# Summing edge groups into node rows: a PSUM accumulator addressed by the slot's tile in place of an SBUF accumulator

## The edit

The node sums now accumulate in PSUM over all slots: 256 columns of each of the ten tiles in banks 0 to 4, the nine other columns of all tiles in bank 7. Six matmuls with zeros open these banks and six close them; a slot multiplies its one-hot twice, into the tile's 256 columns and into its nine. The one-hots come from one VectorE comparison each, in ten buffers in place of three, the first ten of them and the first three of thirteen scaling units ahead of VectorE's last message. ScalarE's part, VectorE's additions and GpSimd's clearing of `acc` go. The tiles' numbers are loaded one slot ahead in unrolled code. The self loop and the division read PSUM and go pair by pair. The transposes and the constant rows move to other banks.

```diff
@@ -37,6 +37,8 @@
 PAD = 1 << 14
 TABS = 7
 RH_CUTS = (0, 9, 19, 29, QC - 2)
+HOTS = 10
+UNITS = (0, 3, 6, 9, 12, 15, 19, 22, 25, 29, 32, 36, QC - 2, QC)
 HQ = H * QC // 2
 BIG = 1.0e30
...
 
         RH = arena[:, 0:QC * SUMW].rearrange("p (q w) -> p q w", q=QC)
-        acc = blk[0:PR, 0:T * SUMW].rearrange("p (t w) -> p t w", t=T)
+        acc = blk[0:PR, 0:T * HID].rearrange("p (t w) -> p t w", t=T)
         XL2 = blk[0:PR, T * SUMW:T * (SUMW + XLW)].rearrange("p (t w) -> p t w", t=T)
...
@@ -215,13 +217,17 @@
                       for i in range(2))
         xr1 = flat(XR[:, :, :])
         right = xr1[0:1, 0:2 * HQ + 1]
-        hot = xr1[:, 170:170 + 3 * PR].rearrange("p (k n) -> p k n", k=3)
+        hot = arena[:, QC * SUMW:QC * SUMW + HOTS * PR].rearrange("p (k n) -> p k n", k=HOTS)
         FG, MF = (xr1[:, a:a + 2 * HQ].rearrange("p (h q) -> p h q", h=H) for a in (545, 713))
+        zeros = arena[0:1, QC * SUMW + HOTS * PR:QC * SUMW + HOTS * PR + 512]
         opens = uns[:, 0, :]
         b2r = [flat(TAB[0:3, :, :])[:, 0:512].bitcast(f32), flat(oo[0:3, :, :])]
         gbc = blk[0:PR, 5250:5250 + D]
 
-        ps = [ctx.enter_context(nc.psum_tensor(f"ps{i}", [128, 512], f32)) for i in range(8)]
+        psum = ctx.enter_context(nc.psum_tensor("psum", [128, 8 * 512], f32))
+        ps = [psum[:, 512 * i:512 * i + 512] for i in range(8)]
+        node_sums = psum[0:PR, 0:T * HID].rearrange("p (t w) -> p t w", t=T)
+        node_extra = ps[7][0:PR, 0:T * (SUMW - HID)].rearrange("p (t w) -> p t w", t=T)
 
 
...
@@ -283,6 +289,11 @@
 
         step_of = lambda n: next(u for u in range(QC) if n in mix_groups(u))
         NORM_STEPS = [step_of(8 * b + 7) + 1 for b in range(NB)]
+
+        def column_of(slot, tile):
+
+            return nc.s_assert_within(tile * (QC - 1) + slot, 0, T * QC - 1, skip_runtime_bounds_check_because=
+                                      "tile t takes the slots from (its first chunk) + t up to (the next tile's) + t")
 
         def alone(eng, s, value):
...
                 sp.dma_start(xin[:, t % 2, :], x[rows, :]).then_inc(x_here[t % 2], 16)
 
-            sp.wait_ge(slot_dve, 3 + 27)
+            sp.wait_ge(slot_pe, 3 + 27)
             for t in range(2):
...
                 for j in range(G):
                     g.indirect_dma_start(XL[:, r, j, :], None, xl_tab[:, :],
                                          bass.IndirectOffsetOnAxis(TAB[:, q, j:j + 1], 0)).then_inc(xl_here[r], 16)
-            pool.wait_ge(g_pe, T)
-            pool.wait_ge(mix_pe, GROUPS)
-            g.memset(acc, 0.0).then_inc(acc_zero, 1)
-
             def store_x2(t):
...
@@ -692,17 +699,6 @@
                 if u + 2 < QC:
                     weigh(u + 2, u + 2)
 
-            act.wait_ge(ngm_ready, 1)
-            with act.Fori(0, SLOTS // 3) as i:
-                for k in range(3):
-                    s = 3 * i + k
-                    t0 = act.value_load(slot_i[0:1, bass.ds(s, 1)], min_val=0, max_val=T - 1)
-                    at_slot = nc.s_assert_within(t0 * (QC - 1) + s, 0, T * QC - 1, skip_runtime_bounds_check_because=
-                                                 "tile t takes the slots from (its first chunk) + t up to (the next tile's) + t")
-                    alone(act, slot_pe, 3 + s - 2)
-                    a.activation(hot[:, k, :], cols[:, 0:PR], ACT.Abs, scale=-1.0, bias=ngm[:, bass.ds(at_slot, 1)]).then_inc(apart, 1)
-                    act.wait_ge(apart, s + 1)
-                    a.activation(hot[:, k, :], hot[:, k, :], ACT.Relu, scale=-1.0, bias=ones[:, 0:1]).then_inc(hot_ready, 1)
             act.wait_ge(ssq_sum, 1)
             a.activation(rq[:, :], rq[:, :], ACT.Sqrt).then_inc(nq_act, 1)
...
                 for h in range(2):
                     act.wait_ge(cb_pe, 2 * e + h + 1)
-                    a.copy(cbc[:, 1 - e, 512 * h:512 * h + 512], ps[6 + h][0:PR, :]).then_inc(cb_act, 1)
+                    a.copy(cbc[:, 1 - e, 512 * h:512 * h + 512], ps[(7, 4)[h]][0:PR, :]).then_inc(cb_act, 1)
 
             def deviation(t):
...
@@ -1044,6 +1038,50 @@
                 TT(FG, MR[:, :, :], seg, ALU.subtract).then_inc(shift_ready, 1)
                 at.add(TT(MF, seg, opens[:, None, :].to_broadcast([128, H, QC]), ALU.mult))
 
+            def tile_of(s):
+                return dve.value_load(slot_i[0:1, s:s + 1], min_val=0, max_val=T - 1)
+
+            def hot_rows(s, tile):
+                if s >= HOTS:
+                    dve.wait_ge(slot_pe, 3 + s - HOTS + 1)
+                TT(hot[:, s % HOTS, :], cols[:, 0:PR], ngm[:, bass.ds(column_of(s, tile), 1)].to_broadcast([128, PR]),
+                   ALU.is_equal).then_inc(hot_ready, 1)
+
+            by_chunk = lambda ap: ap.rearrange("p h q -> p q h")
+            FQ = by_chunk(FG)
+            r4 = RH[:, :, 0:HID].rearrange("p q (h d) -> p q h d", h=H)
+
+            def extra_columns(a, z):
+                w = slice(a, z)
+                TT(RH[:, w, HID:HID + H], DN[:, w, :], FQ[:, w], ALU.mult)
+                v.tensor_copy(RH[:, w, HID + H:HID + 2 * H], by_chunk(MF)[:, w])
+                v.tensor_copy(RH[:, w, SUMW - 1], opens[:, w])
+
+            def scale_unit(i):
+                a, z = UNITS[i], UNITS[i + 1]
+                if a == 0:
+                    dve.wait_ge(factor_act, 1)
+                    at.wait()
+                for k in range(4):
+                    if a <= RH_CUTS[k] < z:
+                        dve.wait_ge(o_here[k], 16)
+                if a in RH_CUTS[:4]:
+                    extra_columns(a, RH_CUTS[RH_CUTS.index(a) + 1] + (2 if a == RH_CUTS[3] else 0))
+                if z == QC:
+                    dve.wait_ge(o_ready, 2 + QC)
+                TT(r4[:, a:z], r4[:, a:z], FQ[:, a:z, :, None].to_broadcast([128, z - a, H, DH]), ALU.mult).then_inc(rh_ready, 1)
+
+            def hots_ahead():
+                dve.wait_ge(ngm_ready, 1)
+                dve.wait_ge(scores, QC)
+                v.memset(zeros, 0.0).then_inc(zero_row, 1)
+                tile = tile_of(0)
+                for s in range(HOTS):
+                    ahead = tile_of(s + 1)
+                    hot_rows(s, tile)
+                    tile = ahead
+                return tile
+
             score(0, 0, 1)
             score(1, 1, 1)
             message(0, 0)
@@ -1052,6 +1090,9 @@
                     score(u + 2, u + 2, (u + 2) // RING + 1)
                 if u == QC - 2:
                     segment_maxima()
+                    next_tile = hots_ahead()
+                    for i in range(3):
+                        scale_unit(i)
                 if u + 1 < QC:
...
@@ -1066,73 +1107,45 @@
             dve.wait_ge(kq_act, 4 * T)
             TT(rq[:, :], ssq[:, :, 0], ssq[:, :, 1], ALU.add).then_inc(ssq_sum, 1)
 
-            dve.wait_ge(factor_act, 1)
-            dve.wait_ge(sums, QC)
-            at.wait()
-            heads_last = lambda ap: ap.rearrange("p h q -> p q h")
-            FQ = heads_last(FG)
-            r4 = RH[:, :, 0:HID].rearrange("p q (h d) -> p q h d", h=H)
-            TT(RH[:, :, HID:HID + H], DN[:, :, :], FQ, ALU.mult)
-            v.tensor_copy(RH[:, :, HID + H:HID + 2 * H], heads_last(MF))
-            at.add(v.tensor_copy(RH[:, :, SUMW - 1], opens))
-
-            def scale_sums(q, n):
-
-                w = slice(q, q + n)
-                TT(r4[:, w], r4[:, w], FQ[:, w, :, None].to_broadcast([128, n, H, DH]), ALU.mult).then_inc(rh_ready, 1)
-
-            def add_slot(s, k):
-                t0 = dve.value_load(slot_i[0:1, bass.ds(s, 1)], min_val=0, max_val=T - 1)
-                at_t = acc[:, bass.ds(t0, 1), :].rearrange("p a w -> p (a w)")
-                dve.wait_ge(slot_dve, 3 + s)
-                dve.wait_ge(slot_pe, 3 + s + 1)
-                TT(at_t, at_t, ps[k][0:PR, 0:SUMW], ALU.add).then_inc(slot_dve, 1)
-
-            def scale_part(q):
-                for i in range(4):
-                    if q <= RH_CUTS[i] < q + 3:
-                        dve.wait_ge(o_here[i], 16)
-                if q + 3 > QC - 2:
-                    dve.wait_ge(o_ready, 2 + QC)
-                scale_sums(q, 3)
-
-            scale_part(0)
-            scale_part(3)
-            dve.wait_ge(acc_zero, 1)
-            for i in range(SLOTS // 3):
-                if i < QC // 3 - 2:
-                    scale_part(3 * i + 6)
-                for k in range(3):
-                    add_slot(3 * i + k, k)
+            scaled = 3
+            for s in range(HOTS, SLOTS):
+                while scaled < len(UNITS) - 1 and UNITS[scaled] <= s - HOTS + 7:
+                    scale_unit(scaled)
+                    scaled += 1
+                ahead = tile_of(s + 1) if s + 1 < SLOTS else None
+                hot_rows(s, next_tile)
+                next_tile = ahead
 
             dve.wait_ge(nq_act, 1)
             at.link(TS(rq[:, :], rq[:, :], 1e-12, None, ALU.max))
             at.link(v.reciprocal(rq[:, :], rq[:, :]))
-            dve.wait_ge(slot_dve, 3 + SLOTS)
```

(58 more changed lines are left out.)

## What the kernel has to compute

```python
xn = layernorm(x)
# graph attention (4 heads of 64, HID = 256)
xl, xr = (xn_rms @ W_down) @ Wl, (xn_rms @ W_down) @ Wr
e = einsum(leaky(xl[src] + xr[dst]), att)          # E x 4, self loops appended
p = exp(e - segment_max(e, dst)[dst])
denom = segment_sum(p, dst)
out = segment_sum(p / (denom[dst] + 1e-16) * xl[src], dst)   # 1250 x 256
# mixing: Q, K, V projections of xn with normalised rows, global feature sum(K * V)
x2 = x + out @ W_up + Q * global_feat
# feed-forward: a shared expert and one of two routed experts, on layernorm(x2)
return x2 + ffn(layernorm(x2))
```

## The kernel as it stood

| | before |
|---|---|
| time, median of 3 runs | 1306.63 us (1304.97 to 1307.65) |
| the profiled execution's own time | 1310.53 us |
| span of the profile | 1308.7 us |
| busy: PE, PEld, DVE, ACT, POOL | 84%, 46%, 60%, 48%, 45% |
| last message sum ends, first slot matmul, last slot matmul | 801.6, 806.1, 883.2 us |
| first transpose of node rows | 892.6 us |
| granted TensorE clock, 770 to 806.8 us, then 806.8 to 892.6 us | 0.89, then 0.50 |

### One profiled run, no edit

The page is one execution under the profiler, slowest core; times in us unless marked ns, Lnnn a source line. Parts: engine busy times, 40 slices in busy tenths (PEclk is TensorE's granted clock), DMA queues, the critical chain, the costliest instruction groups (busy, mean ns, idle before and its releaser), DMA issues.

```text
span 1308.7 us, 13061 instructions
## 1 busy us (share of the span) xinstructions
PE 1102.3 (84%) x3269; PEld 606.6 (46%) x3269; DVE 780.0 (60%) x1129; ACT 622.1 (48%) x2215; POOL 593.7 (45%) x589
## 2 busy tenths in 40 slices
PE   2599447998988989997799897886999989899995
PEld 1488324444444445444345443332655556444442
DVE  4477367888788888888777974438444451111221
ACT  1333157777797777977689776551100000111110
POOL 4074277777777777777777730000000013222220
PEclk7699768999988989998899897557999989999998
DMA  6556453444434444344895555512233312322221
GB/s 185 161 174 205 147 175 106 126 127 125 124 107 125 127 125 124 109 128 126 269 303 167 175 142 169 181 59 81 105 100 101 100 48 64 110 75 82 81 78 47
DMA packets 78726, 168.96 MB, mean 129 GB/s; under 512 B 24386, under 2 KB 40962, under 8 KB 78663
## 3 DMA queue, kind: packets, MB, share of 16 engines
q0 software_dynamic: 41088, 88.34, 24.4%
q1 hardware_dynamic: 37575, 79.89, 18.4%
HBM read 135.35 MB, written 34.32 MB: 130 GB/s over the span
## 4 chain that ended last, share of the span: by engine, by line
PE 42%; POOL 20%; DVE 12%; issue 11%; DMA 7%; ACTq 3%; ACT 2%; SPq 1%; DVEq 0%; POOLq 0%
PE ps L1285 33%; POOL arena L485 19%; PE ps L1411 5%; DMA arena<-xl_tab,TAB 4%; DVE arena L981 2%; DVE arena L982 2%; DVE sc L983 2%; ACTq L699 2%; POOL XR L482 2%; ACT XR L703 2%; DMA arena<-in_L_mix_W_k_dram 1%; DVE arena L999 1%; PE ps L1504 1%; DMA xnT_d<-WT 1%; DMA arena<-x_d,inv 1%
## 5 line engine op out<-in xcount | busy, mean ns | idle before, releaser
L485 POOL DMA_INDIRECT arena<-xl_tab,TAB x420 | 429.3, 1022 | 128.0 <-issue 125.6
L1411 PE MATMUL ps<-WT,blk 128*125 128x512 f32 x960 | 426.6, 600 | 2.0 <-ACT WT L567 1.3
L644 ACT ACTIVATE arena<-arena,sc 128x64 f32<-128x64 f32 x1680 | 406.3, 334 | 1.4
L1411 PEld LDWEIGHTS ps<-WT,blk 128*125 128x125 f32 x960 | 183.6, 192 | 221.3 <-issue 215.5
L1285 PE MATMUL ps<-WT,blk 128*125 (+2 forms) x592 | 247.1, 574 | 8.5 <-DVE arena L1180 3.3
L1285 PE MATMUL ps<-arena,ident 128*128 128x256 f32 x420 | 122.7, 449 | 65.8 <-DVE arena L999 65.8
L1285 PEld LDWEIGHTS ps<-WT,blk 128*125 128x125 f32 x592 | 110.6, 191 | 130.3 <-issue 124.4
L1285 PEld LDWEIGHTS ps<-arena,ident 128*128 128x128 f32 x420 | 93.5, 227 | 105.6 <-issue 76.1
L981 DVE TENSOR_TENSOR arena<-arena,ps 128x2560 f32<-128x2560 f32 x42 | 118.5, 2821 | 1.4
L982 DVE SCALAR_TENSOR_TENSOR arena<-arena,ps 128x2560 f32<-128x2560 f32 x42 | 118.5, 2820 | 1.4
L983 DVE TENSOR_REDUCE sc<-arena 128x40 f32<-128x2560 f32 x42 | 118.4, 2820 | 1.4
(11 more groups left out here) (291 smaller groups left out, 1024.8 us busy)
## 6 DMA issues: line engine op xcount, KB each, us to landing
blk<-xnT_d SPq DMA_DIRECT2D x20, 500.0 KB, 5.4
WT<-in_L_ffn_w_dram SPq DMA_DIRECT2D x4, 2048.0 KB, 17.0
arena<-xl_tab,TAB POOLq DMA_INDIRECT x420, 2.8
o_d<-oo SPq DMA_DIRECT2D x40, 128.0 KB, 1.9
arena<-in_x_dram SPq DMA_DIRECT2D x5, 1000.0 KB
xnT_d<-WT SPq DMA_DIRECT2D x5, 1000.0 KB, 10.6
q_d<-wraw SPq DMA_DIRECT2D x10, 500.0 KB
arena<-q_d SPq DMA_DIRECT2D x10, 500.0 KB
```

The source lines that it names most:

```text
L485: g.indirect_dma_start(XL[:, r, j, :], None, xl_tab[:, :], bass.IndirectOffsetOnAxis(TAB[:, q, j:j + 1], 0)).then_inc(xl_here[r], 16)
L644: last = a.mul(m, m, sc[:, r, j, h:h + 1])
L1411: last = mm(ps[n % 3][0:PR, :], XB[i % 2][:, c, :], wt[:, w, c, half], start=c == 0, stop=c == KD - 1)
```

## On the chip

Slower: a run takes 0.6% more time than it did.

The kernel became slower: 1315.82 us, the median of 7 runs (1313.29 to 1316.43), against 1307.06 us of the kernel before (7 runs, 1304.95 to 1310.09). The ratio is 1.006, with a 95% interval of 1.0048 to 1.0072, that is 6 to 9 us, less than 1% of the time. The profiled execution took 1315.55 us, its span is 1313.8 us.

A forecast was written before the change was run, and what follows sets the result against it. It took TensorE's slots (51 us, against about 40 for VectorE) to bound the stage: 77 − 51 − 10 + 2 + 2 gives 20 to 22 us less, 1285 us, 8 times in 10 between 1268 and 1300; faster 0.89.

The forecast's parts named there:

- The cost of a slot: TensorE's four passes per slot: 0.7 us at the high clock, 1.4 at the low; 1.0 with address loads, 51 us in all.
- A denser stream should raise the clock for most of it.: In the slots, TensorE's granted clock, 0.50 before, was to rise for most of the stage, giving 1.0 us a slot.
- The late start: Ahead of the slots: one-hots and scalings delay the last sums about 9 us, twelve zero passes cost 0.43 each; about 10 later.
- Behind the slots: Between slots and transposes: closing zero passes 5 us, but the 2.84 us pass over all nodes shrinks to one pair; gains about 2.
- The warmer clock: In the first up-projection, a higher TensorE clock after the denser slots was to save 2 us.
- the row of 5.96 us: Profile row for eight 512-column TensorE passes, taken as their low-clock price, against 3.67 us at the high clock.
- The strongest way to the other side: Clock stays 0.50: slots 1.4 us, stage 71, start 10 late, 10 of closing zero passes; about 1311 us; slower given 0.07.

## Review

### Why the prediction was wrong

The forecast was 20 to 22 us less, 1285 us; measured were 9 us more, 1315.8. Taken as the sum that it was:

**The cost of a slot, the step that failed first.** The prediction took a slot's four passes as worth 0.7 us at the high clock and 1.4 us at the low one, and, with address loads, a slot as 1.0 us, 51 us for the stage; measured were 65.6 us. The passes were sized well: where nothing held them back the slots came every 0.65 us at the high clock and every 1.27 us at the low one. The address loads were not. In each slot TensorE loads the next tile's number and makes its addresses from it, and that took 1.38 us a slot (31 loads from 844.7 to 886.0 us in the kernel after). Only for the first 15 slots had the loads run ahead; the other 36 went at the pace of the loads, 49.4 of the 65.6 us. At the low clock the profile hides this, as TensorE's records fill 44.84 of 45 us; but in the run with a third wide product added to each slot the clock was 1.00 and the pace 1.38 us all the same. With the tiles written into the code in place of the loads, and all else the same, the stage took 39.8 us and the kernel 1293.0 us (two runs, 1288.3 and 1297.7).

**"A denser stream should raise the clock for most of it."** It did only for about 7 us: up from about 836.5 us, back at 0.50 from about 843.5, after the first slots with gaps. Without the loads it rose at the same place, the eleventh slot, and stayed at 1.00 to the end of the slots. With a third wide product added to each slot, loads kept, it stayed at 1.00 too, for 61 us, and the stage still took 69 us. A raised clock was thus not worth what the prediction took it for, as long as the loads were there; and without the loads the gain hung on the clock, as 51 slots of 1.27 us would make 65 us (an estimate).

The Trainium skill, in "TensorE: Matmul & The Clock Gate", Part 1, says that the throttled state is the default and that sustained activity releases it. The traces agree where the stream had no gaps (1.00 with the loads gone), and do not in the kernel after, where TensorE was busy 44.84 of 45 us by its records and the clock stayed at 0.50. What the clock answers to in such a stream these runs do not settle: at the pace of the loads it was 0.50 in the kernel after and 1.00 with the third product.

**The late start, 16.3 us in place of "about 10".** The mechanism was right, both parts too small. The work put ahead of VectorE's last message was taken at 9 us and took 12.8: a one-hot of 0.29 us came every 0.76 us, because VectorE too loads an address for each, and some gaps were longer (up to 1.33 us). The opening zero passes were taken at 0.43 us each and took 7.6 us in all, since the clock fell to 0.50 midway. Against the two stand 4.5 us that the kernel before too had waited between its last sum and its first slot. Moving that work behind the last message, and nothing else, gave 1304.6 us, 11 us less; moving the zero passes into TensorE's idle time, and nothing else, gave 1309.7 us, 6 us less.

**Behind the slots, 2.8 us lost in place of 2 gained.** The pass over all nodes did shrink to one pair, but the first up-projection needs a copy of transposed rows that VectorE makes only after all five pairs, 15 operations of 0.7 us. The prediction read the first pair's chain and not VectorE's order. It gave the closing zero passes 5 us and no term in its sum; they took 10.6 us of TensorE at a clock of 0.50, 2.0 us of it ahead of VectorE's first operation and 4.1 us ahead of transposes whose rows were ready. The warmer clock saved 0.9 us in the first up-projection (5.05 against 5.96 us), not 2; the row of 5.96 us, read as the price at the low clock, had run at 0.62 in the mean.

The strongest way to the other side that was named, the low clock at 1.4 us a slot with a start 10 us late, came close to what happened (1.3 us, 16 us late) and was given too little chance. That its slot was priced nearly right is luck: passes at the low clock (1.27 us) and address loads (1.38 us) lie close together here, and it was the loads that held most slots. Its 1311 us are 6 us gained in the slots and 10 us lost at the start; the 10 us of closing zero passes that it names are not in it.

The main cause of the measured outcome: the slots' start was put off by 16.3 us, and the slots gained only 11.5 us to pay for it, because TensorE's address loads, one every 1.38 us, set the pace of 36 of the 51. With the work moved behind the last message alone the kernel took 0.9978 of the time before (0.9965 to 0.9991), without the loads alone 0.9893 (0.9807 to 0.9979).

### What to carry to other kernels

A register load in an in-order stream is work of that engine. Count it, with the instructions that make addresses from it, for every engine that takes an address (1.38 us a slot on TensorE here with two products, 1.12 us with one; 0.76 us a one-hot on VectorE, of which the one-hot is 0.29), even if it is placed one slot ahead: a lead of 4 to 9 us was used up after 15 slots. A busy share near 100% at the low clock does not prove that the passes are the limit; look for register loads that keep the same pace at the high clock. Work that is "done ahead" of a message that another engine waits for is on the path: 11 of 12.8 us came back when it was moved. And a wait that the profile puts down to an engine should be checked against that engine's own timeline, as the one-hots here were ready more than 5 us before TensorE was said to wait for them.

The Trainium skill, in "PSUM — Partial Sum Buffer", The four PSUM rules, says that the flag on the last matmul of a group has no observable effect on the hardware. No run here left out the closing zero passes (10.6 us of TensorE after the slots).

### What was not expected of the hardware

Adding 102 passes of 256 columns to the 51 slots lengthened the stage by only 3.4 us (65.6 to 69.0) and the kernel by 2 us: the granted clock was 1.00 from 832 to 893 us in place of 0.50 for most of the stage, and in both kernels most slots went at the pace of the loads, 1.38 us. And the zero passes, 512 columns each with one row of weights, did not hold the clock: it fell from 1.00 (816.5 to 819.6 us) to 0.50 (819.6 to 824.0 us) while TensorE's records show no gap.
